# Attention readout in two halves of 72 gathered columns, with routers and mask prepared among the maxima

## The chip, the cores and the metric

The kernel runs on the 8 cores of one Trainium2 chip, each with one of the 8 batch entries, with no traffic between them. The metric is device time in microseconds (us) of the slowest core. Of one core we speak of five engines: TensorE (PE: matrix products, with its weight loads, PEld), VectorE (DVE), ScalarE (ACT), GpSimd (POOL) and SyncE (SP, which issues most transfers). A small difference is about 0.2% of the time.

## The reference

Four steps on `x` (8, 128, 256), each added to `x`; `_layernorm` goes over the last axis.

```python
x = x + _L0_xattn_ref(_layernorm(x), ctx, mask, mask, Wq, bq, Wk, bk, Wv, bv)   # 16 heads of 8 channels
x = x + _L0_ffn_ref(_layernorm(x), router_w, w_gate, w_up, w_down, sh_gate, ...)   # 16 experts, 4 chosen, and a shared one
x = x + _L1_xattn_ref(_layernorm(x), ctx, mask_BxS2)                               # attention over 128 memory rows
x = x + _L1_ffn_ref(_layernorm(x), gate_w, w_gate, w_up, w_down)                   # 32 experts, 8 chosen
```

The first step is what the change touches. It reads `x` and `ctx` as (channel, position): 128 channels, 256 positions.

```python
q = Wq @ target + bq;  k = Wk @ source + bk;  v = Wv @ source + bv    # (128, 256) each
q, k, v = (t.reshape(HEADS, HEAD_DIM, 256) for t in (q, k, v))         # 16 heads of 8 rows
dot = einsum('hdt,hds->hts', q, k) / sqrt(HEAD_DIM)
mask = target_mask[:, None] * source_mask[None, :]
amap = softmax(mask * dot - (1 - mask) * 1e6, axis=-1) * mask
out = einsum('hts,hds->hdt', amap, v).reshape(128, 256)
```

Heads do not mix and rows of `out` stand in the order of the heads, so the 128 rows of `x` can be handled in another order as long as `Wq` is laid out to match and the result is put back.

## The kernel before

The whole program is one hand-written instruction order for each engine, with semaphores between the engines; nothing schedules it. Each engine takes its instructions strictly in the order in which they are written. Weights stream in by SP into a ring of six groups. Each group of expert weights is split into a high and a low part (`w_hi`, by a cast; `w_lo = raw - w_hi`), so that products can run in a fast format; who does which piece is set by `HIGH_BY` and `LOW_BY`. For the first two groups (`EARLY_GROUPS`) ScalarE makes the high parts and GpSimd the low ones, during the head loop.

The head loop handles the 16 heads as four quads (`c`), each with two halves of the positions (`t` or `s`) and two pairs of heads: 16 steps `i`. One step of the first pass is `scores_for_max(i)` on TensorE (L776, called S(i) here), a product into one of two banks, `ps[4 + i % 2]`, and `maximum(i)` on VectorE (L565, max(i)), which takes the largest score out of that bank. As there are two banks, S(i) waits until max(i - 2) is done. Once a quad has its maxima, `with_maxima` (L798, L801) puts them into the queries, ScalarE copies these out (L425), and the second pass follows, `LAG` = 5 steps behind the first: `scores_for_exp(m)` (L787), `exp(m)` on ScalarE (L435), and `values(c, s)` (L817), for which the values of four heads lie in four column strips of the array. TensorE takes all these steps in one order, so a late one holds up those behind it.

Two quads make a half: ScalarE copies it out of the accumulator (`copy_half`, L429), and `gather_half` (L827) multiplies it by a matrix of zeros and ones (`gather`) that picks the 8 rows of each head and its sum of exponentials. In the kernel before both halves add up in one accumulation of 16 + 128 = 144 columns for each of the two position halves, `ps_read`, and VectorE divides once, at the end: `by_sum` (L630, 32 reciprocals a row), `read_t` (L631). TensorE then multiplies by `centre` (L974), a layer norm without its scale, and the expert layer begins. A part of that product that needs only `h` is made beforehand (L888).

Ahead of the division VectorE has in its order: the four high and three low pieces of group 2 (`low.until(EARLY_GROUPS + 1)`), the routers' weights split into `r_hi` and `r_lo` (L621, L622), which `route` wants only after the readout, and the mask of the third step (`mask_f`, `mask1`, `valid`, L625 to L627), which is wanted far later. GpSimd in the same stretch makes the low pieces of groups 0 and 1 (L313).

Of the kernel before, what the change touches and what calls it, by code (L numbers as in the profile page):

```python
# [13 lines left out]
ALU = mybir.AluOpType  # L14
ACT = mybir.ActivationFunctionType
AX = mybir.AxisListType.X
F32 = mybir.dt.float32
# [33 lines left out]
WARM_NORM, WARM_SPLIT, WARM_COPY, WARM_EXP = (4, 2, 1), 2, 1, 2  # L51
VALUES_LAG = 2


# [17 lines left out]
V_AFTER = 5  # L72
MEM_AFTER = 13
HALF_COPIED_AT = 11
LAG = 5
# [56 lines left out]
def program(nc, a, out):  # L132
    with ExitStack() as ctx:
# [38 lines left out]
        halves = sb("halves", [P, 2, D])  # L172
        gather = sb("gather", [P, 2, HEADS + P])
        by_sum = sb("by_sum", [P, KT, HEADS])
        read_t = sb("read_t", [P, KT, P])
# [30 lines left out]
        ps_half = (ps[1][:, 0:D], ps[3][:, 0:D])  # L206
        ps_read = ps[0][:, 0:KT * (HEADS + P)].rearrange("p (t n) -> p t n", t=KT)
        ps_o = ps[3][:, 0:D]
# [322 lines left out]
        def _(dve):  # L531
# [28 lines left out]
            def maximum(i):  # L560
                c, t, pair = unit_of(i)
                if c >= 2 and i % PER == 0:
# [4 lines left out]
                                  AX, ALU.max, negate=True).then_inc(A["max"], 1)  # L567

            def features_of_values():
                dve.wait_ge(pool_chain, N_CONST)  # L570
                dve.wait_ge(LD["late"], 16)
                dve.wait_ge(A["v_done"], 1)
                for s in range(KT):
                    by_quad = "p (g c d) -> p c g d"
                    dve.tensor_tensor(v_pad[:, s, :].rearrange("p (c n) -> p c n", c=QUADS)[:, :, 0:P]
                                      .rearrange("p c (g n) -> p c g n", g=PER)[:, :, :, 0:HD],
                                      ps_v[:, s * P:(s + 1) * P].rearrange(by_quad, g=PER, c=QUADS),
                                      bv.rearrange(by_quad, g=PER, c=QUADS), ALU.add).then_inc(A["v_ready"], 1)
# [46 lines left out]
            link(dve.tensor_copy(mask_f[:, :], mask_u8[:, :]))  # L625
            dve.tensor_scalar(mask1[:, :], mask_f[0:1, :], 1.0, MASKED, ALU.subtract, ALU.mult).then_inc(B["mask"], 1)
            link(dve.tensor_reduce(valid[:, :], mask_f[:, :], AX, ALU.max))  # L627

            dve.wait_ge(A["gathered"], 1)
            link(dve.reciprocal(by_sum[:, :, :], ps_read[:, :, 0:HEADS]))  # L630
            dve.tensor_tensor(read_t[:, :, :].rearrange("p t (n d) -> p t n d", d=HD),  # L631
                              ps_read[:, :, HEADS:HEADS + P].rearrange("p t (n d) -> p t n d", d=HD),
                              by_sum[:, :, :].unsqueeze(3).to_broadcast([P, KT, HEADS, HD]), ALU.mult).then_inc(A["read"], 1)

# [97 lines left out]
        def _(pe):  # L732
# [72 lines left out]
            def values(c, s):  # L805

                half = c // 2
                if c == 0 and s == 0:
                    pe.wait_ge(consts, N_CONSTS)
                    pe.wait_ge(A["v_ready"], KT)  # L810
                    pe.wait_ge(A["stacked"], stacked(len(FILLS) - 1))
                    for n in range(2):
                        pe.matmul(ps_half[n], half_rows[:, n, :], unmask[:, :], start=True, stop=False, skip_group_check=True)
                pe.wait_ge(A["exp"], PER * c + PAIR * (s + 1))
                for g in range(PER):
                    at = c * P + g * SLOT
                    m = pe.matmul(ps_half[half][g * SLOT:(g + 1) * SLOT, :], v_pad[:, s, at:at + SLOT],  # L817
                                  pair_of(prob, (PER * c + PAIR * s + g // PAIR) % PROBS, g), start=False,
                                  stop=(c % 2 == 1 and s == KT - 1), skip_group_check=True)
                if s == KT - 1:  # L820
                    m.then_inc(A["pv"], 1)

            def gather_half(half):

                pe.wait_ge(A["half_copied"], half + 1)
                for t in range(KT):
                    m = pe.matmul(ps_read[:, t, :], halves[:, half, t * P:(t + 1) * P], gather[:, half, :],  # L827
                                  start=(half == 0 and t == 0), stop=(half == 1 and t == KT - 1), skip_group_check=True)
                return m

# [15 lines left out]
            for i in range(HEADS + LAG):  # L846
# [43 lines left out]
            values(QUADS - 1, KT - 1)  # L890
            gather_half(1).then_inc(A["gathered"], 1)

# [77 lines left out]
            pe.wait_ge(A["centre"], 2)  # L970
            pe.wait_ge(A["read"], 1)
            for k in range(KT):
# [39 lines left out]
def build(nc):  # L1012
    shapes = {"x": [P, D], "mem": [P, D], "proj": [P, N_PROJ], "gather": [P, 2, HEADS + P],
              "late": [P, N_LATE], "mask_row": [QUADS, D], "weights": [GROUPS, P, BLOCKS, BLOCK]}
# [21 lines left out]


def selectors():

# [9 lines left out]
def gatherers():  # L1049

    laid = np.zeros((PER, SLOT, 2, HEADS + P), np.float32)
    for c in range(QUADS):
        for g in range(PER):
            laid[g, (c * HD + SLOT // 2) % SLOT, c // 2, g * QUADS + c] = 1.0
            for row in range(c * HD, (c + 1) * HD):
                laid[g, row, c // 2, HEADS + g * SLOT + row] = 1.0
    return laid.reshape(P, 2, HEADS + P)

# [44 lines left out]
```

## Time and profile before

Three runs took 116.01, 116.05 and 116.07 us; the median is 116.05. The execution that was profiled took 115.92 us.

| | |
|---|---|
| profiled execution, slowest core | 115.92 us |
| its span, first to last instruction | 113.7 us (cores: 113.1 to 113.7) |
| PE busy | 105.9 us (93%) |
| PE weight loads busy | 78.3 us (69%) |
| DVE busy | 76.3 us (67%) |
| ACT busy | 72.5 us (64%) |
| POOL busy | 41.1 us (36%) |
| head loop, first S(0) to last values | 9 to 35 us |
| readout, to the first product of the experts | 35 to 39 us |
| two expert layers | 39 to 74 us and 80 to 111 us |

The span is what the trace covers; the time of a run has some 2 us more around it. Times in a row are in us from the start of the span. Busy shares are means over the whole program; what a move of instructions is worth depends on who waits at that place, so the rows below are taken from the stretch between 21 and 37 us and from a few other places where the same kinds of instruction meet.

### The profile page before, as it was taken

To read this page: it belongs to the slowest core of one execution; us is meant where nothing else is said; L and a number is where in the kernel's file an instruction comes from. 1 tells how busy PE (TensorE), PEld (TensorE's weight loads), DVE (VectorE), ACT (ScalarE), POOL (GpSimd) and SP (SyncE) were. 2 spreads that over 40 slices of the span, in tenths; PEclk is the share of its full clock that TensorE was granted. 3 is DMA by queue.
4 is the path that set the end of the run, shared out by engine and by line. 5 is a ranking of instruction groups with operands and counts; after the bars stand their busy time and mean duration, and the time that the engine had idled before them with its cause. 6 is when DMAs were issued, how large, how long until landed. Compare 5 with 4: busy or idle time off the path is not lost.

```text
span 113.7 us, 1806 instructions; the slowest of 8 cores (113.1 to 113.7 us)
## 1 busy us (share of the span) xinstructions
PE 105.9 (93%) x570; PEld 78.3 (69%) x570; DVE 76.3 (67%) x197; ACT 72.5 (64%) x130; POOL 41.1 (36%) x55
## 2 busy tenths in 40 slices
PE   5889999999997899999999999997899999999990
PEld 2334486556653688888888898734687888888870
DVE  0666999465998458999948658673669998240401
ACT  4246947497876189899584954977499997222300
POOL 7981089994524000412422404130000899000000
PEclk9999999999999999999999999999999999999999
DMA  3899999999992027206999999999970000000001
GB/s 87 129 306 288 352 322 366 340 326 359 344 353 75 0 68 206 98 0 187 233 269 310 298 330 326 317 310 324 342 267 6 0 0 0 0 0 0 0 0 46
DMA packets 6784, 21.56 MB, mean 190 GB/s; under 512 B 884, under 2 KB 1784, under 8 KB 6776
## 3 DMA queue, kind: packets, MB, share of 16 engines
q1 hardware_dynamic: 6632, 21.32, 60.1%
q10 hardware_dynamic: 144, 0.13, 0.4%
q8 instruction: 4, 0.07, 0.2%
q14 instruction: 4, 0.03, 0.1%
HBM read 21.32 MB, written 0.13 MB: 189 GB/s over the span
## 4 chain that ended last, share of the span: by engine, by line
PE 84%; DMA 4%; ACT 4%; DVE 3%; issue 1%; SPq 1%; DVEq 0%
PE ps L929 32%; PE ps L950 20%; PE ps L736 5%; PE ps L939 5%; PE ps L787 4%; DMA sel_in<-in_sel 4%; PE ps L776 4%; PE ps L817 4%; PE ps L753 2%; PE ps L801 2%; ACT L522 1%; PE ps L827 1%; PE ps L974 1%; PE ps L798 1%; DVE x L691 1%
## 5 line engine op out<-in xcount | busy, mean ns | idle before, releaser
L313 POOL TENSOR_TENSOR w_lo<-raw,w_hi 128x512 fp32r<-128x512 f32 x19 | 29.1, 1543 | 48.9 <-ACT w_hi L403 46.5
L403 ACT ACTIVATE w_hi<-raw 128x512 fp32r<-128x512 f32 x48 | 27.4, 626 | 0.0
L313 DVE TENSOR_TENSOR w_lo<-raw,w_hi 128x512 fp32r<-128x512 f32 x33 | 26.3, 846 | 1.5 <-ACT w_hi L403 1.4
L950 PE MATMUL ps<-w_down,unitT 128*128 128x256 f32 (+1 forms) x104 | 24.5, 380 | 0.0
L678 DVE SCALAR_TENSOR_TENSOR arena<-arena,rout,ps 128x96 f32<-128x96 f32 (+12 forms) x59 | 15.2, 324 | 11.0 <-ACT arena L487 10.3
L950 PEld LDWEIGHTS ps<-w_down,unitT 128*128 128x128 f32 (+1 forms) x104 | 18.8, 190 | 2.4 <-issue 0.3
L929 PE MATMUL ps<-w_hi,hT_hi 128*128 128x512 f32 (+1 forms) x52 | 18.0, 427 | 0.6 <-ACT hT_hi L472 0.6
L929 PE MATMUL ps<-w_hi,hT_lo 128*128 128x512 f32 (+1 forms) x52 | 16.2, 393 | 0.0
L929 PE MATMUL ps<-w_lo,hT_hi 128*128 128x512 f32 (+1 forms) x52 | 16.2, 392 | 0.0
L736 PE MATMUL ps<-zeros 128*128 128x512 bf16 x42 | 13.7, 423 | 1.5 <-DVE zeros L580 1.2
L487 ACT ACTIVATE arena<-ps,rstd 128x512 f32<-128x512 f32 (+1 forms) x13 | 8.8, 685 | 9.7 <-PE ps L929 9.7
L565 DVE TENSOR_REDUCE neg_max<-ps 128x2 f32<-128x512 f32 x16 | 10.8, 690 | 4.8 <-PE ps L776 4.8
L493 ACT ACTIVATE unitT<-ps 128x512 f32<-128x512 f32 x13 | 7.8, 598 | 6.6 <-PE ps L939 6.2
L435 ACT ACTIVATE arena<-ps 128x512 f32<-128x512 f32 x16 | 9.2, 596 | 4.1 <-PE ps L787 3.9
L929 PEld LDWEIGHTS ps<-w_hi,hT_lo 128*128 128x128 f32 x52 | 9.8, 188 | 2.2
L929 PEld LDWEIGHTS ps<-w_lo,hT_hi 128*128 128x128 f32 x52 | 9.7, 187 | 2.2
L929 PEld LDWEIGHTS ps<-w_hi,hT_hi 128*128 128x128 f32 x52 | 9.3, 189 | 2.7 <-ACT hT_hi L472 1.2
L736 PEld LDWEIGHTS ps<-zeros 128*128 128x128 bf16 x42 | 3.6, 107 | 6.7 <-issue 4.6
L776 PE MATMUL ps<-k_bd,q_st 128*128 128x512 f32 x16 | 7.9, 492 | 0.2
L939 PE MATMUL ps<-late,arena 128*128 128x128 f32 (+1 forms) x52 | 7.8, 272 | 0.0
L939 PEld LDWEIGHTS ps<-late,arena 128*128 128x128 f32 (+1 forms) x52 | 6.4, 140 | 1.7
L787 PE MATMUL ps<-q_st,k_bd 128*128 128x256 f32 x32 | 7.1, 309 | 0.3 <-ACT q_st L425 0.2
(152 smaller groups left out, 113.6 us busy)
## 6 DMA issues: line engine op xcount, KB each, us to landing
raw<-in_weights SPq DMA_DIRECT2D x26, 512.0 KB, 9.1
w_down<-in_weights SPq DMA_DIRECT2D x13, 512.0 KB, 9.2
late<-in_late SPq DMA_DIRECT2D x1, 242.0 KB, 4.0
gather<-in_gather SPq DMA_DIRECT2D x1, 144.0 KB, 11.3
proj<-in_proj ACTq DMA_DIRECT2D x1, 131.0 KB, 3.0
x<-in_x SPq DMA_DIRECT2D x1, 128.0 KB, 2.8
mem<-in_mem SPq DMA_DIRECT2D x1, 128.0 KB, 2.7
out_x<-x SPq DMA_DIRECT2D x1, 128.0 KB, 1.9
```

The costliest lines, as they stand in the source:

```text
L313: eng.tensor_tensor(piece("lo", j, p), piece("raw", j, p), piece("hi", j, p).bitcast(F32), ALU.subtract).then_inc(lo_done[who], 1)
L403: high = Splitter(act, "A", lambda o, i: act.activation(o, i, ACT.Copy))
L435: act.activation(prob[:, i % PROBS, :], ps_exp(i)[:, :], ACT.Exp, scale=float(HD) ** -0.5).then_inc(A["exp"], 1)
L487: act.activation(gate[:, j % 2, 0:n], ps[j % 2][:, 0:n], ACT.Silu, scale=rstd[:, layer:layer + 1]).then_inc(F["silu"], 1)
L565: dve.tensor_reduce(neg_max[:, c % 2, t, :].rearrange("p (g n) -> p g n", g=PER)[:, pair * PAIR:(pair + 1) * PAIR, ROW_MAX], ps[4 + i % 2] ...
L678: ins = dve.scalar_tensor_tensor(unit[:, j % 2, at:end], gate[:, j % 2, at:end], comb[:, e:e + 1], ps[4 + j % 2][:, at:end], ALU.mult, ALU ...
L736: pe.matmul(ps[bank][:, :], zeros[:, 0:P], zeros[:, :], start=True, stop=True)
L776: pe.matmul(ps[4 + i % 2][:, :], q_st[:, c, t * P:(t + 1) * P], k_bd[:, c, pair * PAIR:(pair + 1) * PAIR, :], start=True, stop=True).then_ ...
L787: m = pe.matmul(ps_exp(i)[:, g * D:(g + 1) * D], k_bd[:, c, pair * PAIR + g, s * P:(s + 1) * P], q2_st[:, c % 2, :], start=True, stop=True)
L929: m = pe.matmul(o, rows_part[:, k, :], weights_part[:, slot, b, k * UNITS:k * UNITS + n], start=(i == 0), stop=(i == len(steps) - 1))
L939: m = pe.transpose(ps[6 + j % 2][0:n, c * P:(c + 1) * P], unit[:, j % 2, c * P:c * P + n], ident)
L950: m = pe.matmul(ps_acc, unitT[0:n, j % 2, u], w_down[0:n, j % DOWN_RING, w], start=(j == first and c == 0), stop=(j == last and c == chunk ...
```

## The change

- **Order of rows.** The host lays out the rows of `x` by quads of heads (`by_quad`), the columns of `Wq` to match, and puts the result back (`by_head`). The rows of `read_t` that belong to a half then lie together.
- **Two products instead of one sum.** Each half has its own product of 8 + 64 = 72 columns, and its own division, `readout(half)`. The second gather writes over the first one's bank and so waits for `A["read"]`. `readout(0)` stands on VectorE between the pieces of group 2, `readout(1)` at the end.
- **Values by pairs.** `values` waits for the exponentials of two heads, makes these two, waits for the next two.
- **Product with `h`.** It goes one step later, behind the scores of the last exponential.
- **Routers and mask.** `r_hi` and `r_lo` are made after max(9), `mask_f`, `mask1` and `valid` after max(11).

```diff
+GATHERED = HEADS // 2 + P // 2
+ROUTERS_AFTER, MASK_AFTER = 9, 11
...
-        ps_read = ps[0][:, 0:KT * (HEADS + P)].rearrange("p (t n) -> p t n", t=KT)
+        ps_read = ps[0][:, 0:KT * GATHERED].rearrange("p (t n) -> p t n", t=KT)
...
+            def readout(half):
+                rows = slice(half * (P // 2), (half + 1) * (P // 2))
+                dve.wait_ge(A["gathered"], half + 1)
+                link(dve.reciprocal(by_sum[:, half, :, :], ps_read[:, :, 0:HEADS // 2]))
+                dve.tensor_tensor(read_t[:, :, rows].rearrange("p t (n d) -> p t n d", d=HD),
+                                  ps_read[:, :, HEADS // 2:].rearrange("p t (n d) -> p t n d", d=HD),
+                                  by_sum[:, half, :, :].unsqueeze(3).to_broadcast([P, KT, HEADS // 2, HD]),
+                                  ALU.mult).then_inc(A["read"], 1)
...
                 maximum(i)
+                if i == ROUTERS_AFTER:
+                    link(dve.tensor_copy(r_hi[:, :], routers))
+                    dve.tensor_tensor(r_lo[:, :], routers, r_hi[:, :].bitcast(F32), ALU.subtract).then_inc(routers_split, 1)
+                if i == MASK_AFTER:
+                    dve.wait_ge(LD["mask_u8"], 16)
+                    link(dve.tensor_copy(mask_f[:, :], mask_u8[:, :]))
+                    dve.tensor_scalar(mask1[:, :], mask_f[0:1, :], 1.0, MASKED, ALU.subtract, ALU.mult).then_inc(B["mask"], 1)
+                    link(dve.tensor_reduce(valid[:, :], mask_f[:, :], AX, ALU.max))
...
+            low.until(EARLY_GROUPS + 0.5)
+            readout(0)
             low.until(EARLY_GROUPS + 1)
-            link(dve.tensor_copy(r_hi[:, :], routers))
-            dve.tensor_tensor(r_lo[:, :], routers, r_hi[:, :].bitcast(F32), ALU.subtract).then_inc(routers_split, 1)
-            dve.wait_ge(LD["mask_u8"], 16)
...
-            link(dve.reciprocal(by_sum[:, :, :], ps_read[:, :, 0:HEADS]))
...
+            readout(1)
...
-                pe.wait_ge(A["exp"], PER * c + PAIR * (s + 1))
                 for g in range(PER):
+                    if g % PAIR == 0:
+                        pe.wait_ge(A["exp"], PER * c + PAIR * s + g // PAIR + 1)
...
                 pe.wait_ge(A["half_copied"], half + 1)
+                if half:
+                    pe.wait_ge(A["read"], half)
...
-                if i == HEADS + LAG - 2:
+                if i == HEADS + LAG - 1:
                     pe.wait_ge(A["deviation"], 1)
...
-            pe.wait_ge(A["read"], 1)
+            pe.wait_ge(A["read"], 2)
```

VectorE between the maxima, from the stacking of the last quad on, before:

```order
L558 TENSOR_SCALAR k_st<-ps,proj 128x256
L558 TENSOR_SCALAR q_st<-ps,proj 128x256
L565 TENSOR_REDUCE neg_max<-ps 128x2 x6
L616 COPY memT<-ps 128x256
L565 TENSOR_REDUCE neg_max<-ps 128x2 x2
L310 CAST w_hi<-raw 128x512
```

and now:

```order
L560 TENSOR_SCALAR k_st<-ps,proj 128x256
L560 TENSOR_SCALAR q_st<-ps,proj 128x256
L567 TENSOR_REDUCE neg_max<-ps 128x2 x2
L622 CAST r_hi<-late 128x100
L623 TENSOR_TENSOR r_lo<-late,r_hi 128x100
L567 TENSOR_REDUCE neg_max<-ps 128x2 x2
L626 CAST mask_f<-mask_u 128x128
L627 TENSOR_SCALAR mask<-mask_f 1x128
L628 TENSOR_REDUCE valid<-mask_f 128x1
L567 TENSOR_REDUCE neg_max<-ps 128x2 x2
L636 COPY memT<-ps 128x256
L567 TENSOR_REDUCE neg_max<-ps 128x2 x2
```

Two casts, two subtractions or scalings and a reduction now stand between maxima, the first two after max(9), the other three after max(11). VectorE at the end of the loop, from the third cast of group 2 on, before:

```order
L310 CAST w_hi<-raw 128x512
L313 TENSOR_TENSOR w_lo<-raw,w_hi 128x512
L310 CAST w_hi<-raw 128x512
L621 CAST r_hi<-late 128x100
L622 TENSOR_TENSOR r_lo<-late,r_hi 128x100
L625 CAST mask_f<-mask_u 128x128
L626 TENSOR_SCALAR mask<-mask_f 1x128
L627 TENSOR_REDUCE valid<-mask_f 128x1
L630 RECIPROCAL by_sum<-ps 128x32
L631 TENSOR_TENSOR read_t<-ps,by_sum 128x256
```

and now, from the second low piece of group 2 on:

```order
L315 TENSOR_TENSOR w_lo<-raw,w_hi 128x512
L575 RECIPROCAL by_sum<-ps 128x16
L576 TENSOR_TENSOR read_t<-ps,by_sum 128x2x64
L312 CAST w_hi<-raw 128x512
L315 TENSOR_TENSOR w_lo<-raw,w_hi 128x512
L312 CAST w_hi<-raw 128x512
L575 RECIPROCAL by_sum<-ps 128x16
L576 TENSOR_TENSOR read_t<-ps,by_sum 128x2x64
```

The routers and the mask have gone from between the last cast and the division, and a division of half the width stands ahead of the third cast. TensorE from the scores of the last two exponentials on (L787 before, L797 now), before:

```order
L787 MATMUL ps<-q_st,k_bd 128x256 x2
L888 MATMUL ps<-late,h 128x128 [waits a_deviation]
L888 MATMUL ps<-late,h 128x128
L787 MATMUL ps<-q_st,k_bd 128x256 x2
L817 MATMUL ps<-arena,v_pad 32x256 [waits a_exp]
L817 MATMUL ps<-arena,v_pad 32x256 x3
L817 MATMUL ps<-arena,v_pad 32x256 [waits a_exp]
L817 MATMUL ps<-arena,v_pad 32x256 x3
L827 MATMUL ps<-gather,halves 128x144 [waits a_half_copied]
L827 MATMUL ps<-gather,halves 128x144
```

and now:

```order
L797 MATMUL ps<-q_st,k_bd 128x256 x4
L828 MATMUL ps<-arena,v_pad 32x256 [waits a_exp]
L828 MATMUL ps<-arena,v_pad 32x256
L828 MATMUL ps<-arena,v_pad 32x256 [waits a_exp]
L828 MATMUL ps<-arena,v_pad 32x256
L901 MATMUL ps<-late,h 128x128 [waits a_deviation]
L901 MATMUL ps<-late,h 128x128
L828 MATMUL ps<-arena,v_pad 32x256 [waits a_exp]
L828 MATMUL ps<-arena,v_pad 32x256
L828 MATMUL ps<-arena,v_pad 32x256 [waits a_exp]
L828 MATMUL ps<-arena,v_pad 32x256
L840 MATMUL ps<-gather,halves 128x72 [waits a_read,a_half_copied]
```

The product with `h` (L888, now L901) has gone from ahead of the last scores to between the last two values products, each of which has two waits now.

## Rows read from the trace of the kernel before

**Rows 1.** The page's chain that ended last, its shares of the span by engine.
```profile
PE 84%; DMA 4%; ACT 4%; DVE 3%; issue 1%; SPq 1%; DVEq 0%
```
**Rows 2.** Timeline of PE, S(11), S(12), S(14): start, length, engine, line, shapes.
```profile
23.37 0.50 PE L776 MATMUL ps<-k_bd,q_st 128*128 128x512 f32 x1
...
23.94 0.40 PE L776 MATMUL ps<-k_bd,q_st 128*128 128x512 f32 x1
...
26.75 0.40 PE L776 MATMUL ps<-k_bd,q_st 128*128 128x512 f32 x1
```
**Rows 3.** Timeline of DVE, 21 to 26 us: max(9), max(10), max(11) with max(12).
```profile
21.69 0.69 DVE L565 TENSOR_REDUCE neg_max<-ps 128x2 f32<-128x512 f32 x1 [1.35 <-PE ps L776]
22.67 0.69 DVE L565 TENSOR_REDUCE neg_max<-ps 128x2 f32<-128x512 f32 x1 [0.29 <-PE ps L776]
23.90 1.29 DVE L565 TENSOR_REDUCE neg_max<-ps 128x2 f32<-128x512 f32 x2 [0.54 <-PE ps L776]
```
**Rows 4.** Timeline of POOL, 21 to 27 us.
```profile
21.65 1.28 POOL L313 TENSOR_TENSOR w_lo<-raw,w_hi 128x512 fp32r<-128x512 f32 x1
...
22.89 1.29 POOL L313 TENSOR_TENSOR w_lo<-raw,w_hi 128x512 fp32r<-128x512 f32 x1
...
24.26 1.28 POOL L313 TENSOR_TENSOR w_lo<-raw,w_hi 128x512 fp32r<-128x512 f32 x1
...
25.49 1.28 POOL L313 TENSOR_TENSOR w_lo<-raw,w_hi 128x512 fp32r<-128x512 f32 x1
```
**Rows 5.** Timeline of DVE, casts and subtractions from SBUF to SBUF elsewhere.
```profile
29.02 0.75 DVE L310 CAST w_hi<-raw 128x512 fp32r<-128x512 f32 x1
...
33.50 0.42 DVE L310 CAST w_hi<-raw 128x512 fp32r<-128x512 f32 x1
...
33.84 0.20 DVE L621 CAST r_hi<-late 128x100 fp32r<-128x100 f32 x1
34.07 1.37 DVE L622 TENSOR_TENSOR r_lo<-late,r_hi 128x100 fp32r<-128x100 f32 x1
...
88.36 3.09 DVE L313 TENSOR_TENSOR w_lo<-raw,w_hi 128x512 fp32r<-128x512 f32 x5
```
**Rows 6.** Timeline of POOL, the instructions that ran beside those.
```profile
28.21 1.28 POOL L313 TENSOR_TENSOR w_lo<-raw,w_hi 128x512 fp32r<-128x512 f32 x1 [1.43 <-ACT w_hi L403]
...
34.06 1.27 POOL L313 TENSOR_TENSOR w_lo<-raw,w_hi 128x512 fp32r<-128x512 f32 x1 [2.09 <-DVE w_hi L310]
...
88.50 4.10 POOL L313 TENSOR_TENSOR w_lo<-raw,w_hi 128x512 fp32r<-128x512 f32 x1 [13.57 <-ACT w_hi L403]
```
**Rows 7.** The chain of waits, 30 to 37 us: start, length, what.
```profile
30.56 0.49 PE ps L827 x4
...
32.90 0.44 PE ps L888 x4
...
34.26 0.68 PE ps L817 x8
...
35.41 0.77 PE ps L827 x4
...
36.27 0.37 DVE by_sum L630
...
36.66 0.44 DVE read_t L631
```
**Rows 8.** Timeline of PE, the last two values products (the second's later passes).
```profile
33.51 0.64 PE L817 MATMUL ps<-arena,v_pad 128*32 128x256 f32 x8
...
34.50 0.40 PE L817 MATMUL ps<-arena,v_pad 128*32 128x256 f32 x4
```
**Rows 9.** Timeline of ACT, the last four exponentials.
```profile
31.57 1.09 ACT L435 ACTIVATE arena<-ps 128x512 f32<-128x512 f32 x2 [0.59 <-PE ps L787]
32.94 1.28 ACT L435 ACTIVATE arena<-ps 128x512 f32<-128x512 f32 x2 [0.28 <-PE ps L787]
```
**Rows 10.** Timeline of DVE at 17 us, a product of 128 columns out of PSUM.
```profile
16.87 0.28 DVE L575 TENSOR_TENSOR v_pad<-ps,late 128x128 f32<-128x128 f32 x1
```

More of the change, by code:

```diff
@@ L172, in program @@
         halves = sb("halves", [P, 2, D])
-        gather = sb("gather", [P, 2, HEADS + P])
-        by_sum = sb("by_sum", [P, KT, HEADS])
+        gather = sb("gather", [P, 2, GATHERED])
+        by_sum = sb("by_sum", [P, 2, KT, HEADS // 2])
         read_t = sb("read_t", [P, KT, P])
@@ L618, in _ @@
                     features_of_values()
+            low.until(EARLY_GROUPS + 0.5)
+            readout(0)
             low.until(EARLY_GROUPS + 1)
-            link(dve.tensor_copy(r_hi[:, :], routers))
-            dve.tensor_tensor(r_lo[:, :], routers, r_hi[:, :].bitcast(F32), ALU.subtract).then_inc(routers_split, 1)
-            dve.wait_ge(LD["mask_u8"], 16)
[L625 to L629, printed above, removed]
-            link(dve.reciprocal(by_sum[:, :, :], ps_read[:, :, 0:HEADS]))
-            dve.tensor_tensor(read_t[:, :, :].rearrange("p t (n d) -> p t n d", d=HD),
-                              ps_read[:, :, HEADS:HEADS + P].rearrange("p t (n d) -> p t n d", d=HD),
-                              by_sum[:, :, :].unsqueeze(3).to_broadcast([P, KT, HEADS, HD]), ALU.mult).then_inc(A["read"], 1)
+            readout(1)
             def features(i, f):
@@ L825, in gather_half @@
                 pe.wait_ge(A["half_copied"], half + 1)
+                if half:
+                    pe.wait_ge(A["read"], half)
                 for t in range(KT):
                     m = pe.matmul(ps_read[:, t, :], halves[:, half, t * P:(t + 1) * P], gather[:, half, :],
-                                  start=(half == 0 and t == 0), stop=(half == 1 and t == KT - 1), skip_group_check=True)
-                return m
+                                  start=(t == 0), stop=(t == KT - 1), skip_group_check=True)
+                m.then_inc(A["gathered"], 1)
             pe.wait_ge(zeroed, 1)
@@ L890, in _ @@
             values(QUADS - 1, KT - 1)
-            gather_half(1).then_inc(A["gathered"], 1)
+            gather_half(1)
             def turn(i, rows):
@@ L1012, in build @@
 def build(nc):
-    shapes = {"x": [P, D], "mem": [P, D], "proj": [P, N_PROJ], "gather": [P, 2, HEADS + P],
+    shapes = {"x": [P, D], "mem": [P, D], "proj": [P, N_PROJ], "gather": [P, 2, GATHERED],
               "late": [P, N_LATE], "mask_row": [QUADS, D], "weights": [GROUPS, P, BLOCKS, BLOCK]}
@@ L1035, in by_quad, with by_head @@
     return rows.reshape((PER, QUADS, HD) + rows.shape[1:]).swapaxes(0, 1).reshape(rows.shape)
+def by_head(rows):
+    return rows.reshape((QUADS, PER, HD) + rows.shape[1:]).swapaxes(0, 1).reshape(rows.shape)
 def selectors():
@@ L1049, in gatherers @@
 def gatherers():
-    laid = np.zeros((PER, SLOT, 2, HEADS + P), np.float32)
+    laid = np.zeros((PER, SLOT, 2, GATHERED), np.float32)
     for c in range(QUADS):
         for g in range(PER):
[L1054 to L1057, printed above, removed]
+            n = c % 2 * PER + g
+            laid[g, (c * HD + SLOT // 2) % SLOT, c // 2, n] = 1.0
+            for d in range(HD):
+                laid[g, c * HD + d, c // 2, HEADS // 2 + n * HD + d] = 1.0
+    return laid.reshape(P, 2, GATHERED)
 def kernel(**inputs):
@@ L1079 @@
     consts[1, :, ROW_MASK] = NEG_Q
-    proj = np.concatenate([by_quad(a["L0_xattn_Wk"]), by_quad(a["L0_xattn_Wq"]), by_quad(a["L0_xattn_bk"])[None],
+    proj = np.concatenate([by_quad(a["L0_xattn_Wk"]), by_quad(by_quad(a["L0_xattn_Wq"]).T).T, by_quad(a["L0_xattn_bk"])[None],
                            by_quad(a["L0_xattn_bq"])[None], consts.reshape(2, P)])
@@ L1093 @@
         maps.append({
-            "in_x": np.ascontiguousarray(a["x"][b]), "in_mem": np.ascontiguousarray(mem),
+            "in_x": np.ascontiguousarray(by_quad(a["x"][b])), "in_mem": np.ascontiguousarray(mem),
             "in_proj": np.ascontiguousarray(np.concatenate([proj[0:P].T, proj[P:2 * P].T, proj[2 * P:].T, mask.reshape(KT, P).T], 1)),
@@ L1101 @@
     result = run_bass_kernel_spmd(nc, maps, core_ids=list(range(CORES)))
-    return np.stack([result.results[b]["out_x"] for b in range(CORES)])
+    return np.stack([by_head(result.results[b]["out_x"]) for b in range(CORES)])
```

## The prediction

> **What bounds the kernel now.** I read the chain of waits first, as it shows what sets the end: TensorE holds 84% of it [rows 1]. Only at the end of the head loop, from 34 to 37 us, does it go round the engines: last exponential, last values, ScalarE's copy, gather product, VectorE's division, centring product [rows 7]. Every length there moves the end of the kernel, since the two expert layers behind it follow TensorE and shift as a block. Then I read the timelines of the engines in the stretch from 21 to 29 us, where the change puts new work on VectorE. S(i) is the product whose maxima max(i) takes; S(i) overwrites what max(i-2) has read, so S(12) waits for max(10), and S(14) for max(12). TensorE works in order: a late S(12) holds up all behind it. In the profile max(10) is done at 23.36 and S(12) starts at 23.94 [rows 2, 3]: 0.58 us to spare. VectorE looks idle between two maxima (22.38 to 22.67), but that tells nothing of what else it needs. GpSimd runs four subtractions of 1.28 us back to back from 21.65 to 26.78 [rows 4].
>
> **The routers between max(9) and max(10).** The cast r_hi and the subtraction r_lo leave the end and go here. Alone the cast took 0.20 us; r_lo took 1.37 us in the profile, for 100 columns, and it ended (35.44) 0.11 after a GpSimd subtraction that began with it (35.33) [rows 5, 6]. The cast of w_hi at 29.02 took 0.75 instead of the 0.42 of the one at 33.50, and ended 0.28 after GpSimd's subtraction (28.21 + 1.28 = 29.49) [rows 5, 6]. So a cast and a two-input subtraction in SBUF stand still until the running GpSimd instruction is done. (The Trainium skill, "Advanced Engine Details and Errata", section "VectorE Performance Modes", has this as a rule: VectorE's second SBUF port is shared with GpSimd, and the two block each other. By it r_hi, r_lo, mask_f and mask1 are held and the maxima, which read PSUM, are not; the trace agrees, as max(9) took its 0.69 beside GpSimd.)
> Step by step: max(9) ends at 22.38; r_hi waits for GpSimd's first subtraction, to 22.93, and ends 0.28 - (0.42 - 0.20) = 0.06 later, at 22.99. r_lo must wait for r_hi and then finds the second subtraction (22.89 to 24.18, pushed by r_hi's 0.07 to 24.25); it ends 0.11 later, at 24.36. Back to back a maximum adds 0.61 (1.29 for two, less 0.68): max(10) ends at 24.97. S(12) starts 0.05 later (an estimate), 25.02 instead of 23.94, and takes 0.50 instead of 0.40, like the S(11) at 23.37 [rows 2]. **Cost: 1.08 + 0.10 = 1.18 us**, nothing of it hidden: TensorE has no idle stretch to give back before the end of the loop. If nothing were held, r_hi and r_lo would end at about 22.8, max(10) at 23.4, and the cost would be 0; that is the lower bound. The upper one stands with the rivals.
>
> **The mask after max(11).** max(11) now ends at 25.58. mask_f, a cast, waits for the third subtraction (25.54, by now some 0.14 late: 25.68), mask1 for the fourth (26.78, now about 27.0); valid adds about 0.2, and max(12) ends near 28.0. TensorE comes to S(14) at 26.75 + 1.18 = 27.93 and starts it at 28.05, again 0.10 slower [rows 2]. **Cost 0.22**; 0 if mask1, which has one partition only, is not held. I take 0.22, by the cast at 29.02, the nearest row. max(13), max(14) and max(15) then follow TensorE.
>
> **The end of the loop** [rows 7 to 10].
> - The product with h (0.44, 32.90) goes behind S'(15), the scores of the last exponential, and behind values(3,0). S'(15) is then ready before ScalarE has finished exponential 14, and the last two exponentials run in 1.09 like the pair at 31.57, not in 1.28: 0.19 earlier. But TensorE has the same work to do before the last values: it was through at 33.51 + 0.64 = 34.15, and the values started at 34.26. Gain 0.11 (0 to 0.19).
> - Values by pairs: the eight passes of four heads start four by four (34.26, and again from 34.50 [rows 8]) and take 0.64 together. The four heads run side by side, so waiting with only two for the last exponential saves next to nothing: 0.01, where half the length would be 0.3. (By the Trainium skill, "TensorE: Matmul & The Clock Gate", section "Part 3: Packing small matmuls", column tiles run at once and each further one adds some 4 ns; by that the gain is an estimated 0.01, and the trace agrees.)
> - The gather: 72 columns instead of 144. Four passes of 144 columns took 0.49 and four of 128 took 0.44, so they go by columns; but 128 columns of weights are loaded for each whatever its width. Between 0.25 (all by columns) and 0; I take 0.10, three passes at 0.11 and half of the last.
> - VectorE: the gather ended at 35.41 + 0.77 = 36.18, the division began at 36.27; 0.04 to 0.05 is what other steps of the chain take, so the wait behind valid is worth 0.04 to 0.07. Take 0.06.
> - Division of 16 instead of 32 columns: of 0.37, between 0 and half; take 0.10. read_t with 128 instead of 256: 0.44 becomes about 0.28, as the 128-column product of the same kind took [rows 10]: 0.14.
> - readout(0) goes between VectorE's subtractions, from about 32.4 in the old time, and adds some 0.55 there. VectorE ends its last cast near 34.6, long before the second gather: cost 0. Without that cover it would be 0.55.
> **Gain at the end: 0.11 + 0.01 + 0.10 + 0.06 + 0.10 + 0.14 = 0.52 us** (0.25 to 0.8). The smaller gather transfer, the host's order of the rows and the two waits within a values product cost nothing that a row shows.
>
> **Sum.** +1.18 + 0.22 - 0.52 = +0.88. The profiled execution took 115.92 us (span 113.7, the rest lies around it and stays), so 116.80; the runs' median of 116.05 stands 0.13 above the profiled one: **116.9 us**.
>
> **The rivals.**
> - *VectorE slips in* (faster). If r_lo also gets in at 22.93, before the second subtraction takes hold, it ends near 23.25, max(10) at 23.9, and S(12) loses 0.1; or nothing is held at all. The mask then costs 0 to 0.2. The gain at the end is left: 115.5 to 115.9. For it: I have no row of a VectorE pair that waits while GpSimd stands back to back. Against: r_lo lost to a GpSimd instruction that began 0.01 before it [rows 5, 6].
> - *GpSimd keeps hold* (much slower). At 88.50 one GpSimd subtraction took 4.10 instead of 1.28, because VectorE's five, back to back (88.36, 3.09 long), let nothing between [rows 5, 6]. GpSimd's second subtraction begins 0.04 before the first ends. If it keeps hold likewise, r_hi waits until 24.18, and r_lo for the third (25.54) or the fourth (26.78): max(10) ends at 26.3 or 27.5, S(12) is 2.5 to 3.7 late, less 0.52: 118.0 to 119.2. It decides from the first 0.06 us in which r_hi gets no turn.
> - *The pairs break up the four heads.* If a wait in the middle makes three rounds of two, each values product is 0.24 longer (34.50 - 34.26); seven in the loop make 1.7: 118.6. Against: no values product in the loop but the last waited.
> - *Both moves nearly cancel*: the mask free, the gain 0.8, S(12) held for one subtraction less: within 0.2 of before.
>
> **How the numbers follow.** Forecast 0.58, with its own range 116.3 to 117.3 (loss 1.1 to 1.5, gain 0.25 to 0.8). VectorE slips in 0.16. GpSimd keeps hold 0.17. Pairs 0.04. Cancel 0.05. About 0.2% (0.23 us) is what a measurement of this kernel can tell from no change. Faster than 115.82: 0.17; within: 0.06; slower: 0.77. The range of 115.6 to 118.2 holds the forecast, most of the fast case and the nearer form of GpSimd's hold, 0.83 in all.
>
> **What would show it.** r_lo of over 1 us between two maxima, ending about 0.11 after a GpSimd subtraction, and TensorE idle for about 1.1 us ahead of one S; mask1 or mask_f over 1 us; then a division of about 0.27 and a read_t of 0.28 at the end, and the last values still 0.64 from the first start. If r_lo takes 0.3 us there, the forecast is wrong and the kernel is faster; if r_hi itself takes 1.9 us, it is too low.

## The result, and the profile after

Six runs of the changed kernel took 116.64 to 117.23 us, median 116.94, beside 116.06 for six runs of the kernel before: 1.0076 times as long, 95% interval 1.0060 to 1.0092. Single executions of about 130 us, in which the cores of one die show a lower granted clock, are left out of every ratio and interval here, while the medians count them, which moves none by more than 0.05. The profiled execution took 116.64 us with a span of 114.7; the granted clock was 1.000 on every core.

The page's busy times after, with the share of the span and the count of instructions:

```profile
PE 106.9 (93%) x570; PEld 78.9 (69%) x570; DVE 77.6 (68%) x199; ACT 72.3 (63%) x130; POOL 41.1 (36%) x55
```

VectorE is busy for 1.3 us more than before (76.3) with only two instructions more (199 instead of 197): time in which an instruction is held counts as busy. The two profiles show different cores, and in the one after everything ahead of the change stands 0.15 us later: max(9) starts at 21.84 instead of 21.69 [rows 3]. That 0.15 is taken off wherever a row of after is set against a row of before. VectorE after, from max(9) to max(13) (start, length, engine, line, operation, shapes, and in brackets the idle time ahead and what ended it):

```profile
21.84 0.69 DVE L567 TENSOR_REDUCE neg_max<-ps 128x2 f32<-128x512 f32 x1 [1.35 <-PE ps L786]
22.45 0.68 DVE L622 CAST r_hi<-late 128x100 fp32r<-128x100 f32 x1
23.17 1.26 DVE L623 TENSOR_TENSOR r_lo<-late,r_hi 128x100 fp32r<-128x100 f32 x1
24.35 1.28 DVE L567 TENSOR_REDUCE neg_max<-ps 128x2 f32<-128x512 f32 x2
25.55 0.21 DVE L626 CAST mask_f<-mask_u 128x128 f32<-128x128 uint8 x1
25.79 1.18 DVE L627 TENSOR_SCALAR mask<-mask_f 1x128 bf16<-1x128 f32 x1
26.90 0.27 DVE L628 TENSOR_REDUCE valid<-mask_f 128x1 f32<-128x128 f32 x1
27.20 1.29 DVE L567 TENSOR_REDUCE neg_max<-ps 128x2 f32<-128x512 f32 x2
```

GpSimd's four subtractions beside them:

```profile
21.79 1.28 POOL L315 TENSOR_TENSOR w_lo<-raw,w_hi 128x512 fp32r<-128x512 f32 x1
23.02 1.28 POOL L315 TENSOR_TENSOR w_lo<-raw,w_hi 128x512 fp32r<-128x512 f32 x1
24.38 1.27 POOL L315 TENSOR_TENSOR w_lo<-raw,w_hi 128x512 fp32r<-128x512 f32 x1
25.62 1.27 POOL L315 TENSOR_TENSOR w_lo<-raw,w_hi 128x512 fp32r<-128x512 f32 x1
```

And TensorE's S(12) and S(14):

```profile
25.18 0.47 PE L786 MATMUL ps<-k_bd,q_st 128*128 128x512 f32 x1 [0.93 <-DVE neg_max L567]
...
28.02 0.43 PE L786 MATMUL ps<-k_bd,q_st 128*128 128x512 f32 x1
```

The first subtraction ends at 21.79 + 1.28 = 23.07 and r_hi at 23.13; the second at 24.30 and r_lo at 24.43; the fourth at 26.89 and mask1 at 26.97. So three of the moved instructions end 0.06 to 0.13 after a GpSimd subtraction, whatever they have to do themselves. GpSimd pays nothing: its four start where they did in the kernel before, to 0.03 [rows 4]. S(12) starts at 25.18 - 0.15 = 25.03 instead of 23.94 [rows 2]: 1.09 late, with 0.93 us in which TensorE stands still and waits for a maximum. S(14) shows no such wait.

The end of the loop after, as the chain of waits has it (start, length, what):

```profile
34.41 0.57 PE ps L828 x8
34.98 0.64 PE ps L901 x4
35.62 0.61 PE ps L828 x8
...
36.26 0.39 ACT halves L431
...
36.70 0.67 PE ps L840 x4
37.36 0.86 PE ps L746 x4
38.23 1.05 PE ps L987 x8
```

VectorE's last division, and the first product of the expert layer:

```profile
37.40 0.26 DVE L575 RECIPROCAL by_sum<-ps 128x16 f32<-128x16 f32 x1 [1.69 <-PE ps L840]
37.69 0.29 DVE L576 TENSOR_TENSOR read_t<-ps,by_sum 128x128 f32<-128x128 f32 x1
...
39.73 0.50 PE L942 MATMUL ps<-w_hi,hT_hi 128*128 128x512 f32 x1 [0.26 <-ACT hT_hi L474]
```

The two steps of the kernel before that are set against these and stand in no row so far, ScalarE's copy and the first product of the experts:

```profile
34.97 0.39 ACT L429 ACTIVATE halves<-ps 128x256 f32<-128x256 f32 x1 [0.76 <-PE ps L817]
...
38.84 0.74 PE L929 MATMUL ps<-w_hi,hT_hi 128*128 128x512 f32 x2 [0.26 <-ACT hT_hi L472]
```

How far after lies behind before at each step, with the 0.15 off: S(12) 1.09, ScalarE's copy of the half 36.26 - 34.97 - 0.15 = 1.14, the gather 1.14, `by_sum` 0.98, `read_t` 0.88 [rows 7], and the first product of the experts 39.73 - 38.84 - 0.15 = 0.74. So 1.1 us are lost between the maxima, 0.4 come back between the gather and the experts, and the profiled executions differ by 0.72.

### The profile page after: what moved, and what is told of

Read it like the earlier page. It is cut to its first block, busy times and chain, and to the rows that moved or that the text cites. A ratio compares the mean times of both kernels' runs of the same rounds, so it can differ in the third digit from the quotient of the medians.

```text
span 114.5 us, 1804 instructions; the slowest of 8 cores (114.2 to 114.7 us)
## 1 busy us (share of the span) xinstructions
PE 106.3 (93%) x566; PEld 79.0 (69%) x570; DVE 77.0 (67%) x199; ACT 72.3 (63%) x130; POOL 41.3 (36%) x55
## 4 chain that ended last, share of the span: by engine, by line
PE 87%; DVE 5%; ACT 4%; issue 1%; DVEq 0%; ACTq 0%
PE ps L942 32%; PE ps L963 20%; PE ps L746 9%; PE ps L952 5%; PE ps L786 4%; PE ps L828 4%; PE ps L797 3%; PE ps L763 2%; PE ps L811 2%; DVE neg_max L567 1%; ACT L524 1%; DVE r_lo L623 1%; PE ps L808 1%; PE ps L987 1%; DVE x L701 1%
## 5 line engine op out<-in xcount | busy, mean ns | idle before, releaser
L746 PE MATMUL ps<-zeros 128*128 128x512 bf16 x38 | 13.2, 441 | 2.0 <-DVE zeros L592 1.2
L797 PE MATMUL ps<-q_st,k_bd 128*128 128x256 f32 x32 | 6.8, 305 | 0.3 <-ACT q_st L427 0.2
```

Of the source, the lines that this page charges most:

```text
L746: pe.matmul(ps[bank][:, :], zeros[:, 0:P], zeros[:, :], start=True, stop=True)
L797: m = pe.matmul(ps_exp(i)[:, g * D:(g + 1) * D], k_bd[:, c, pair * PAIR + g, s * P:(s + 1) * P], q2_st[:, c % 2, :], start=True, stop=True)
```

## The experiments

Each kernel is the changed one with the edit shown, except where it says the kernel before. Two measures are given: the median with the ratio to the kernel before in the same block of runs, and from the trace the stage from the start of max(9) to the first product of the experts. That stage takes 38.84 - 21.69 = 17.15 us before and 39.73 - 21.84 = 17.89 after, and needs no correction for the core: within one profiled execution it is the same to 0.04 on all eight cores, while the start of max(9) lies anywhere from 21.0 to 22.1 us.

| kernel | median, us | ratio to before, 95% | stage, us | stage against before |
|---|---|---|---|---|
| the change | 116.94 | 1.0076 (1.0060 to 1.0092) | 17.89 | +0.74 |
| routers after max(13) | 116.93 | 1.0083 (1.0070 to 1.0096) | 18.12 | +0.97 |
| GpSimd held | 115.94 | 0.9997 (0.9985 to 1.0009) | 17.06 | -0.09 |
| both put back | 115.98 | 1.0002 (0.9991 to 1.0013) | 17.19 | +0.04 |
| before, routers after max(9) | 117.11 | 1.0097 (1.0080 to 1.0115) | 18.29 | +1.14 |
| both behind the division | 115.63 | 0.9970 (0.9956 to 0.9983) | 16.75 | -0.40 |
| and h behind the gather | 115.31 | 0.9949 (0.9934 to 0.9965) | 16.53 | -0.62 |
| mask behind, routers after max(9) | 116.74 | 1.0069 (1.0052 to 1.0085) | 17.91 | +0.76 |
| routers behind, mask after max(11) | 116.57 | 1.0060 (1.0040 to 1.0079) | 17.75 | +0.60 |
| both behind, h back | 115.57 | 0.9979 (0.9965 to 0.9992) | 16.73 | -0.42 |
| h behind the gather, no pairs | 115.34 | 0.9956 (0.9936 to 0.9976) | 16.57 | -0.58 |

Medians in one block of runs stand beside 115.96 (the first four experiments), 115.93 (the next four) and 115.87 (the last two) for the kernel before.

### Routers after max(13)

```diff
-ROUTERS_AFTER, MASK_AFTER = 9, 11
+ROUTERS_AFTER, MASK_AFTER = 13, 11
```

> The changed kernel with one number changed: the routers' split stands after max(13) instead of max(9). There GpSimd has no subtraction running in the profile of the kernel before (26.78 to 28.21). Theory A (the split is held by GpSimd's subtractions, and that delay of S(12) is the whole loss): r_hi about 0.20 and r_lo about 0.28 us there, no idle time ahead of S(12), and the time falls by the 1.16 that TensorE lost at S(12): 116.94 - 1.16 = about 115.8, so the gain at the end of the loop shows alone, -0.2 to -0.4 against before. Rival B (it is the extra work on VectorE between maxima that delays the scores, GpSimd beside the point): the delay moves to the products that wait for max(14) or max(15), and the time stays within 0.3 of 116.9. Rival C (the loss sits at the mask after max(11), whose mask1 took 1.18): S(14) is still late, 116.5 or more.

It was 116.93, as slow as the change. VectorE and, below it, S(14) and GpSimd's fifth subtraction:

```profile
24.94 1.12 DVE L626 CAST mask_f<-mask_u 128x128 f32<-128x128 uint8 x1
26.10 1.20 DVE L627 TENSOR_SCALAR mask<-mask_f 1x128 bf16<-1x128 f32 x1
...
28.73 1.25 DVE L622 CAST r_hi<-late 128x100 fp32r<-128x100 f32 x1
30.01 0.26 DVE L623 TENSOR_TENSOR r_lo<-late,r_hi 128x100 fp32r<-128x100 f32 x1
...
28.27 0.50 PE L786 MATMUL ps<-k_bd,q_st 128*128 128x512 f32 x1 [0.93 <-DVE neg_max L567]
...
28.63 1.28 POOL L315 TENSOR_TENSOR w_lo<-raw,w_hi 128x512 fp32r<-128x512 f32 x1 [1.42 <-ACT w_hi L405]
```

Theory A lost its number: S(12) was on time, but now the mask, which had cost nothing after the change, made S(14) stand still for 0.93. Its cast, 0.21 after the change, took 1.12. The late max(13) then put r_hi onto GpSimd's fifth subtraction (28.63 to 29.91; r_hi ends at 29.98). Rival C named the place, S(14), and its time. Rival B came out with the right time, but GpSimd is not beside the point: r_lo, with GpSimd at rest, took 0.26. The late r_hi cost something too, at the place that B named: TensorE waited another 0.16 for max(15), and the stage is 0.37 longer than with the mask alone after max(11) (18.12 against 17.75, a run further down). GpSimd's part had to be tested with nothing on VectorE moved.

### GpSimd held

```diff
+                if c == QUADS - 1:
+                    pool.wait_ge(A["max"], 11)
                 low.until(POOL_AFTER_BLOCKS[c - DIRECT_BLOCKS])
```

> The changed kernel with the routers' split left after max(9), but GpSimd's four back-to-back subtractions wait until max(10) is done; nothing else is touched on VectorE. Theory A (GpSimd's subtractions hold the split): r_hi about 0.20, r_lo about 0.28, max(10) ends about 1.1 us earlier, no idle time of TensorE ahead of S(12); about 115.8. mask1 still meets a subtraction and takes up to 1.2 without making S(14) late; the first casts of group 2 on VectorE may take up to 0.8 longer, behind which there is over 1 us to spare. Rival B (the split is long for a reason of its own at this place, such as what TensorE or the transfers do there): r_hi stays near 0.7 and r_lo near 1.26, 116.9.

VectorE's two router instructions and mask1, and TensorE's S(14):

```profile
22.44 0.20 DVE L624 CAST r_hi<-late 128x100 fp32r<-128x100 f32 x1
22.68 0.26 DVE L625 TENSOR_TENSOR r_lo<-late,r_hi 128x100 fp32r<-128x100 f32 x1
...
25.09 1.19 DVE L629 TENSOR_SCALAR mask<-mask_f 1x128 bf16<-1x128 f32 x1
...
27.26 0.50 PE L788 MATMUL ps<-k_bd,q_st 128*128 128x512 f32 x1 [0.21 <-DVE neg_max L569]
```

The same instructions in the same place take 0.20 and 0.26 instead of 0.68 and 1.26, and the time is that of before: GpSimd's subtractions are the cause, not the place. The 115.8 expected was missed by 0.14, because mask1 still met a subtraction and S(14) started 0.36 late (27.26 - 21.84 from max(9) on, against 26.75 - 21.69), 0.21 of it a wait that the row shows.

### Both put back, ahead of the last division

```diff
-                if i == ROUTERS_AFTER:
...
-                if i == MASK_AFTER:
...
             low.until(EARLY_GROUPS + 1)
+            link(dve.tensor_copy(r_hi[:, :], routers))
...
+            link(dve.tensor_reduce(valid[:, :], mask_f[:, :], AX, ALU.max))
             readout(1)
```

> The changed kernel with routers and mask put back to where they stood, between VectorE's last cast and the last division; all else of the change stays. Theory A: S(12) is on time as in the kernel before (gain 1.16), but readout(0) has pushed VectorE's last cast by 0.55, so r_lo (held by GpSimd's last subtraction, which starts at the end of that cast) ends near 36.0 in the time of the kernel before, the mask's three instructions take 0.65 more, and the last division starts 0.6 us after the second gather is done: 116.94 - 1.16 + 0.6 = 116.4, slower than before by 0.2 to 0.5. Rival (the halves alone are worth their 0.3 to 0.4 whatever stands on VectorE): 115.7 to 115.8, as with the routers after max(13).

It came out at no change, 115.98. VectorE's valid and last division:

```profile
36.39 0.27 DVE L640 TENSOR_REDUCE valid<-mask_f 128x1 f32<-128x128 f32 x1
36.69 0.26 DVE L575 RECIPROCAL by_sum<-ps 128x16 f32<-128x16 f32 x1
```

The place was right and the size too large. The division follows `valid` with no idle time, at 36.69, while the second gather was done at 35.56 + 0.67 = 36.23; so 0.42 of the gain of the halves is spent on waiting for VectorE. Dividing in halves without moving the routers and the mask gains nothing: the earlier division pushes VectorE's last cast back, by 0.48 counted from max(9).

### The kernel before, with the routers after max(9)

```diff
                 maximum(i)
+                if i == 9:
+                    link(dve.tensor_copy(r_hi[:, :], routers))
+                    dve.tensor_tensor(r_lo[:, :], routers, r_hi[:, :].bitcast(F32), ALU.subtract).then_inc(routers_split, 1)
...
             low.until(EARLY_GROUPS + 1)
-            link(dve.tensor_copy(r_hi[:, :], routers))
...
```

> The kernel before with one thing of the change: the routers' split after max(9); the mask, the one gather and the one division stay as they were. Theory A: the same r_hi of 0.7 and r_lo of 1.26, S(12) 1.1 late, the whole loss without any gain: 116.06 + 1.16 - 0.07 (VectorE free before the last gather ends) = 117.15. Rival D (the loss came out of the other parts, the values by pairs or the halves, and the late S(12) is made up for by TensorE's waits later in the loop): within 0.3 of 116.06.

The routers alone, with nothing of the rest, cost 1.15 us (117.11 - 115.96), and the trace shows the same wait at S(12):

```profile
25.20 0.47 PE L777 MATMUL ps<-k_bd,q_st 128*128 128x512 f32 x1 [0.95 <-DVE neg_max L565]
```

It also shows whether the work ahead of the division had cost the kernel before anything. VectorE's valid and division:

```profile
36.64 0.27 DVE L628 TENSOR_REDUCE valid<-mask_f 128x1 f32<-128x128 f32 x1
37.57 0.36 DVE L631 RECIPROCAL by_sum<-ps 128x32 f32<-128x32 f32 x1 [0.66 <-PE ps L828]
```

Here VectorE has nothing to do for 0.66 ahead of the division, and the division still starts 0.87 after the gather's start (36.70), as in the kernel before (36.27 - 35.41 = 0.86 [rows 7]). So there was no wait behind `valid` to be won. With 72 columns that stretch is 0.70 (37.40 - 36.70 in after).

### Both behind the last division, and the product with `h` behind the gather

```diff
-                if i == ROUTERS_AFTER:
...
-                if i == MASK_AFTER:
...
             readout(1)
+            link(dve.tensor_copy(r_hi[:, :], routers))
...
+            link(dve.tensor_reduce(valid[:, :], mask_f[:, :], AX, ALU.max))
```

> The changed kernel with routers and mask taken out of the loop and put behind the last division, where VectorE has nothing to do for 1.53 us until the sum with x (its five instructions take 1.0 us when nothing holds them; GpSimd's last subtraction is done by then). Theory A: S(12) and S(14) on time, no VectorE work between the last cast and the division, so the gain at the end of the loop is seen alone. By the stages of the run with GpSimd held, where S(14) was still 0.37 late and the time that of before, it is about 0.4: 115.96 - 0.4 = 115.55. Rival (the gain of the halves is spent again, because TensorE's four zero products or the product with h end last there): 115.85 to 116.0.

0.9970: faster, by 0.30 in the median and by 0.40 in the stage. Behind the division nothing on GpSimd runs, and the five instructions are done before the sum with x needs VectorE (the first and the last of the five, then that sum):

```profile
37.01 0.20 DVE L636 CAST r_hi<-late 128x100 fp32r<-128x100 f32 x1
...
37.83 0.27 DVE L641 TENSOR_REDUCE valid<-mask_f 128x1 f32<-128x128 f32 x1
38.70 0.43 DVE L704 TENSOR_TENSOR x<-ps,x 128x256 f32<-128x256 f32 x1 [0.60 <-PE ps L989]
```

The second kernel adds this:

```diff
-                if i == HEADS + LAG - 1:
-                    pe.wait_ge(A["deviation"], 1)
-                    for k in range(KT):
-                        pe.matmul(ps_turn[:, k * P:(k + 1) * P], h[:, k * P:(k + 1) * P], ident, start=(k == 0), stop=False,
...
-            stay_warm(WARM_NORM[0])
+            pe.wait_ge(A["deviation"], 1)
+            for k in range(KT):
+                pe.matmul(ps_turn[:, k * P:(k + 1) * P], h[:, k * P:(k + 1) * P], ident, start=(k == 0), stop=False,
...
```

> As the run with both behind the division, and the product with h is taken from between the last two values products and put behind the last gather, in place of the four zero products that stood there. Theory A: in the changed kernel TensorE, not the last exponential, is late for the last values (the product with h is 0.64 long there, and the values start 0.21 after the last exponential is done); without it they start 0.04 behind the exponential, 0.2 earlier, and behind the gather VectorE's division hides the product: 115.55 - 0.2 = 115.35. Rival: the product with h ends later than the division there, or the clock falls without the zero products, and nothing is gained: 115.5 to 115.7.

0.9949, the fastest of all: 115.31, 0.62 less than before. TensorE's gather, the product with `h`, and the centring product:

```profile
35.32 0.67 PE L838 MATMUL ps<-gather,halves 128*128 128x72 f32 x4 [0.48 <-ACT halves L431]
35.82 0.66 PE L977 MATMUL ps<-late,h 128*128 128x128 f32 x4
36.75 1.13 PE L983 MATMUL ps<-read_t,centre 128*128 128x128 f32 x8 [0.28 <-DVE read_t L576]
```

The product with `h` ends at 36.48 and TensorE still waits 0.28 for VectorE: it is hidden. The gain of 0.22 in the stage over the kernel above comes from the place that the product left: ScalarE's copy starts 0.72 after the last exponential instead of 0.95. In after the chain goes through the four zero products that stood behind the gather (0.86), but they had held nothing up: by the timelines the centring product starts 0.44 after read_t's start with them (38.13 - 37.69) and without (36.75 - 36.31). Without them the mean granted clock was still 1.000.

### One of the two behind the division

Routers after max(9), the mask behind:

```diff
-                if i == MASK_AFTER:
...
             readout(1)
+            dve.wait_ge(LD["mask_u8"], 16)
+            link(dve.tensor_copy(mask_f[:, :], mask_u8[:, :]))
...
```

> The changed kernel with the mask behind the last division and the routers left after max(9). Theory F (the collisions overlap: S(12) is late by the routers, and once it is late the mask's own collision finds TensorE late anyway and costs nothing): the whole loss stays, 116.7 to 116.9 = 115.55 + 1.16. The prediction's own sum, which gave the mask 0.22: 0.22 below the changed kernel, 116.6 to 116.7, with S(14) earlier by that much. Rival (the mask is the larger part): 116.2 or less.

And the reverse, the mask after max(11) and the routers behind:

```diff
-                if i == ROUTERS_AFTER:
...
             readout(1)
+            link(dve.tensor_copy(r_hi[:, :], routers))
...
```

> The changed kernel with the routers behind the last division and the mask left after max(11). Theory F: with S(12) on time mask_f meets GpSimd's third subtraction (about 1.1 instead of 0.21) and mask1 the fourth (1.2), as in the run with the routers after max(13); max(12) ends 1.1 late, S(14) is about 1.05 late: 115.55 + 1.05 = 116.6, nearly as slow as the changed kernel, although its part there was nothing. Rival (the loss of the run with the routers after max(13) came from r_hi at 28.73 and the late max(15)): about 115.6. By the prediction's sum (0.22 for the mask): 115.8.

S(12) and S(14) of the first:

```profile
25.18 0.47 PE L785 MATMUL ps<-k_bd,q_st 128*128 128x512 f32 x1 [0.94 <-DVE neg_max L567]
...
28.03 0.40 PE L785 MATMUL ps<-k_bd,q_st 128*128 128x512 f32 x1
```

VectorE's mask, GpSimd's third and fourth subtraction and S(14) of the second:

```profile
24.69 1.10 DVE L623 CAST mask_f<-mask_u 128x128 f32<-128x128 uint8 x1
25.82 1.20 DVE L624 TENSOR_SCALAR mask<-mask_f 1x128 bf16<-1x128 f32 x1
...
24.42 1.28 POOL L315 TENSOR_TENSOR w_lo<-raw,w_hi 128x512 fp32r<-128x512 f32 x1
...
25.66 1.28 POOL L315 TENSOR_TENSOR w_lo<-raw,w_hi 128x512 fp32r<-128x512 f32 x1
...
27.99 0.50 PE L785 MATMUL ps<-k_bd,q_st 128*128 128x512 f32 x1 [0.92 <-DVE neg_max L567]
```

Both times came out as theory F has them, 116.74 and 116.57. By the stage, against both behind (16.75): the routers alone cost 1.16, the mask alone 1.00, and the two together (the change, 17.89) 1.14. They do not add up. The routers' delay moves max(11), and so the mask, to 25.55, just ahead of the third subtraction's end (25.65): mask_f is spared, mask1 waits for the fourth while TensorE is late anyway, and S(14) starts without a wait at 28.02 with the mask and at 28.03 without. The medians say the same less sharply: 0.81 and 0.64 over before apart, 0.88 together, and the first two intervals overlap with that of the change.

### Product with `h` put back, and values not by pairs

```diff
-                if i == HEADS + LAG - 1:
+                if i == HEADS + LAG - 2:
```

> As the run with both behind the division (115.63, 0.997 of before), with the product with h put back ahead of the scores of the last exponential, as in the kernel before; the values stay by pairs, the halves stay. The prediction's step (the new place gives 0.11, 0 to 0.19): this run is 0.11 slower than that one, 115.74. What the traces now say (at the new place the product with h is 0.64 long instead of 0.44 and stands before the last values, so TensorE takes back what the exponential won): no slower, 115.5 to 115.65, with the last exponentials again 1.28 for two and the last values started by the exponential.

115.57 beside 115.63 with the new place, stage 16.73 beside 16.75: no gain by the move. ScalarE's last two exponentials and TensorE's last two values products, with `h` put back:

```profile
33.14 1.28 ACT L437 ACTIVATE arena<-ps 128x512 f32<-128x512 f32 x2 [0.28 <-PE ps L795]
...
33.72 1.38 PE L826 MATMUL ps<-arena,v_pad 128*32 128x256 f32 x16
```

The exponentials are 0.2 shorter at the new place (1.08 in the trace of after), as forecast, but the last values start behind L901, 0.64 long there instead of 0.44 [rows 7]. ScalarE's copy follows the last exponential by 0.96 in after and by 0.73 here, so the 0.2 is lost again.

Then, from the kernel with `h` behind the gather:

```diff
+                pe.wait_ge(A["exp"], PER * c + PAIR * (s + 1))
                 for g in range(PER):
-                    if g % PAIR == 0:
-                        pe.wait_ge(A["exp"], PER * c + PAIR * s + g // PAIR + 1)
```

> As the run with the product with h behind the last gather (115.31, 0.9949 of before), with the values again waiting for all four exponentials at once; it is the kernel in which the last exponential, and nothing else, starts the last values, so the pairs have their best case here. The prediction's step (four heads run side by side, so the pairs give 0.01): 115.3, the same within 0.1, the last eight passes together again and about 0.64 from the first start to the end. Rival (waiting by pairs saves half of a values product): 0.3 slower, 115.6.

115.34 beside 115.31, stage 16.57 beside 16.53: the pairs are worth at most 0.04 even here. The last values, all eight passes behind the last exponential, as the chain has them:

```profile
33.57 0.60 ACT arena L437
...
34.22 0.68 PE ps L825 x8
```

They take as long as in the kernel before [rows 7], where they waited for all four too. (By the Trainium skill, "TensorE: Matmul & The Clock Gate", section "Part 3: Packing small matmuls", column tiles run side by side; the trace agrees, since making half the heads ahead of the last exponential brings the end forward by no more than those 0.04.)

## Why the prediction was right, and where its steps were not

The time was forecast at 116.9 and came to 116.94. The largest step holds; two smaller steps missed, in opposite directions, and their misses nearly cancel. That the median stands on the forecast to 0.04 is luck, as the sum at the end of this section shows.

- **Routers, forecast +1.18.** Held: S(12) was 1.09 late at its start and the scores behind it 1.16; alone in the kernel before the move cost 1.15 (stage 1.14). r_hi ends 0.06 after the first subtraction, as said, and r_lo just behind the second. That GpSimd's own subtractions would slip by 0.07 did not happen, so max(10) ended near 24.89 instead of 24.97; S(12) then began 0.14 behind it, not the estimated 0.05, which made up for it. Two rivals are settled by the rows of r_hi and r_lo: r_hi got its turn at the first boundary (no hold to 24.18), and r_lo did not get in before the second subtraction, which had begun at 23.02, 0.15 ahead of it. The third, that the pairs break up the four heads, is settled by the values products in the loop, 0.64 long as before. (The Trainium skill, "SBUF — State Buffer", section "SBUF: two separate sides", says that VectorE's instructions in a two-port mode, or with two inputs in SBUF, and GpSimd's share one port pair, which whoever starts first keeps for the whole instruction; r_lo, with two inputs in SBUF, is of the second kind, and its row agrees: 1.26 beside GpSimd, 0.26 without.)
- **Mask, forecast +0.22.** Wrong, it was 0. The step that failed is "max(12) ends near 28.0". The terms named for it, 27.0 + 0.2 + 0.61, give only 27.81, by which S(14) would have been ready before TensorE came at 27.93. The 27.0 was too late as well, as it let GpSimd's subtractions slip, which they did not: in the time of the kernel before mask1 ended at 26.82, max(12) near 27.73, and S(14) began at 27.87 without a wait. The 0.10 for a slower S(14) was 0.03 (0.43 instead of 0.40). mask1's wait for the fourth subtraction was right, on one partition as on 128; mask_f, said to wait for the third, began 0.10 before that one's end and took 0.21, which changed nothing, as mask1 had to wait for the fourth either way. What I did not see at all is that the mask would cost 1.0 if the routers were not there.
- **Product with `h`, forecast -0.11.** Wrong, it was 0 (0.02 the other way by the traces). "TensorE has the same work to do" is the phrase that failed: the product was 0.64 long between two values products instead of 0.44 between two scores, and it became what the last values wait for.
- **The rest of the end, forecast -0.41.** Held in size: 1.14 less 0.74 makes 0.40, and the kernel with nothing else in the way shows -0.40 in the stage. The reciprocal gave 0.10 and read_t 0.13, as forecast, and the pairs at most 0.04. The 0.10 for the gather and the 0.06 for the wait behind valid are right only as a sum: from the gather's start to the division's it is 0.70 instead of 0.86, but that wait did not exist, so all 0.16 came with the narrower gather, and what makes the last 0.06 of it is not shown. readout(0) cost nothing there, because the routers had left; with them put back the cover was gone, and 0.42 with it, a little under the 0.55 I named.

So 1.18 + 0.22 - 0.52 = 0.88 was forecast, and 1.14 + 0 - 0.40 = 0.74 is what the stage shows. The medians differ by 0.88 and the profiled executions by 0.72. Neither is the stage alone. In the profiled executions the spans differ by 1.0 (0.15 ahead of max(9), 0.74 in the stage, 0.11 behind it), and the time around the span was 0.28 shorter after. The profiled time of 116.64 is 0.16 below the 116.80 that the sum gives for it, and it stands 0.30 below its median, where 0.13 had been added. The 0.14 between stage and medians stays unexplained; the runs of the changed kernel alone scatter over 0.6.

## What to carry to other kernels

An idle slot of an engine is only worth something if what it would do there is not held by another engine: look at what runs beside it, not only at the slot's length. Two delays on the same chain need not add (here 1.16 and 1.00 made 1.14), so taking one away may show nothing; take away both, then each. Work that is wanted late belongs behind the step that everyone waits for (here 1.5 us of VectorE behind the last division), not ahead of it, and the same held for the product with `h`.

## What the runs showed of the hardware that was not expected

- One GpSimd subtraction of 1.28 us holds a VectorE instruction on a single partition as long as one on 128: mask1 (1 x 128) took 1.18 to 1.32 beside it and 0.21 to 0.22 alone.
- In this stretch the hold cost VectorE alone: GpSimd's four subtractions took 5.12 before and 5.11 after, with three VectorE instructions waiting on them. At 88.50 in the kernel before it was GpSimd that paid, 4.10 instead of 1.28 [rows 6].
- A cast from bytes is held too: mask_f took 1.10 and 1.12 inside a subtraction and 0.21 at its end. The maxima, which read PSUM, took 0.68 to 0.70 throughout.
